# No state update after the last chunk of a sequence, and W_fc kept by row blocks, in a gated-linear-attention and MLP layer

**Profiler page.** The page is one execution under the profiler, slowest core; times in us unless marked ns, Lnnn a source line. Parts: engine busy times, 40 slices in busy tenths (PEclk is TensorE's granted clock), DMA queues, the critical chain, the costliest instruction groups (busy, mean ns, idle before and its releaser), DMA issues.

```text
span 2038.1 us, 32083 instructions; the slowest of 8 cores (2033.3 to 2038.1 us)
## 1 busy us (share of the span) xinstructions
PE 1992.2 (98%) x9776; PEld 902.9 (44%) x9776; DVE 882.8 (43%) x1435; ACT 772.1 (38%) x1267; POOL 536.9 (26%) x739
## 2 busy tenths in 40 slices
PE   5999999999999999999999999999999999999998
PEld 2444444444444444444444444444444444444443
DVE  2567777878767777755102212320321222013202
ACT  3567655666656766630312203004012031040130
POOL 3322233322222223333700050230500501404200
PEclk9999999999999999999999999999999999999999
DMA  9956564657545454578347066173380560651631
GB/s 155 171 151 185 160 176 114 163 167 195 169 138 148 124 134 137 163 187 210 118 116 194 1 158 152 32 178 102 78 201 32 135 176 4 173 134 48 180 104 62
DMA packets 186675, 276.50 MB, mean 136 GB/s; under 512 B 111392, under 2 KB 128032, under 8 KB 183008
## 3 DMA queue, kind: packets, MB, share of 16 engines
q1 hardware_dynamic: 182608, 253.04, 45.3%
q0 software_dynamic: 3904, 21.40, 6.5%
HBM read 215.83 MB, written 54.53 MB: 133 GB/s over the span
## 4 chain that ended last, share of the span: by engine, by line
PE 93%; DVE 2%; DMA 2%; issue 1%; ACT 1%; DVEq 0%; POOL 0%; SPq 0%; POOLq 0%; ACTq 0%
PE r L757 22%; PE r L702 11%; PE r L538 10%; PE r L623 10%; PE r L598 9%; PE o L725 7%; PE r L725 7%; PE pt L725 3%; PE psc L725 3%; PE r L672 2%; PE o L651 2%; PE o L656 1%; PE o L739 1%; PE r L739 1%; PE r L529 1%
## 5 line engine op out<-in xcount | busy, mean ns | idle before, releaser
L864 ACT ACTIVATE mem<-r,cols 128x512 bf16<-128x512 f32 x256 | 199.3, 779 | 798.0 <-PE r L757 798.0
L757 PE MATMUL r<-mem,wts 128*128 128x512 bf16 x2048 | 443.5, 379 | 0.6 <-ACT mem L864 0.6
L757 PEld LDWEIGHTS r<-mem,wts 128*128 128x128 bf16 x2048 | 200.3, 98 | 242.4 <-issue 1.0
L473 POOL TENSOR_SCALAR lnc<-lnc 128x1 f32<-128x1 f32 x64 | 31.5, 492 | 832.2 <-DVE lnc L1016 734.0
L623 PE MATMUL r<-wts,mem 128*128 128x512 bf16 x1024 | 242.6, 380 | 2.6 <-DVE mem L897 1.6
L538 PE MATMUL r<-mem,wts 128*128 128x512 bf16 x1024 | 236.7, 385 | 5.8 <-DVE mem L889 3.9
L598 PE MATMUL r<-wts,mem 128*128 128x512 bf16 x1024 | 241.9, 379 | 0.0
L702 PE MATMUL r<-wts,mem 128*128 128x512 bf16 x1024 | 222.2, 379 | 0.0
L1035 DVE TENSOR_TENSOR mem<-r,mem 128x512 f32<-128x512 f32 x64 | 44.2, 690 | 375.5 <-PE r L702 375.5
L725 PE MATMUL r<-mem 128*128 128x512 bf16 x640 | 190.8, 379 | 0.8 <-DVE mem L1053 0.8
L725 PE MATMUL o<-mem 128*128 128x512 bf16 x640 | 190.7, 379 | 0.6 <-DVE mem L1053 0.6
(11 more groups left out here) (95 smaller groups left out, 2127.0 us busy)
## 6 DMA issues: line engine op xcount, KB each, us to landing
mem<-wpj_s SPq DMA_DIRECT2D x120, 512.0 KB, 4.4
mem<-WfcT SPq DMA_DIRECT2D x64, 512.0 KB, 5.1
mem<-WpjT SPq DMA_DIRECT2D x64, 512.0 KB, 4.2
og_s<-mem SPq DMA_DIRECT2D x128, 128.0 KB, 4.3
mem<-xin SPq DMA_DIRECT2D x32, 512.0 KB, 6.9
y<-mem SPq DMA_DIRECT2D x31, 512.0 KB, 5.8
mem<-Wo SPq DMA_DIRECT2D x16, 512.0 KB, 5.2
wfc_s<-mem SPq DMA_DIRECT2D x32, 256.0 KB, 3.4
```

The costliest lines, as they stand in the source:

```text
L757: mm = e.matmul(out=R[o % 2][:], lhsT=wfc[:, o * 1024 + k * 128:o * 1024 + (k + 1) * 128], rhs=x1T[:, k * 512:(k + 1) * 512], start=(k == ...
L864: e.activation(out=h1[:, o * 512:(o + 1) * 512], in_=R[o % 2][:], func=AF.Gelu, scale=col(C_SF), bias=col(C_BFC + o)).then_inc(s["ac_h"], 1)
```

**Starting point.**

| what | value |
|---|---|
| time, median of 3 runs | 2040.33 us (2039.12 to 2040.59) |
| the profiled execution | 2039.68 us, span of its slowest core 2038.1 us |
| spans of the 8 cores | 2033.3 to 2038.1 us |
| TensorE busy | 1992.2 us, 98% of the span |
| VectorE, ScalarE, GpSimd busy | 882.8, 772.1, 536.9 us |
| share of TensorE in the chain that ended last | 93% |
| granted TensorE clock, mean by core | 0.997 to 0.999 |

**Reference program.**

```python
# attention, per head (4 heads, dk 256, dv 512), L = 2048
def step(S, inp):
    q_c, k_c, v_c, g_c = inp
    b = jnp.cumsum(g_c, axis=2)
    b_last = b[:, :, -1:, :]
    q_g = q_c * jnp.exp(b) * scale
    k_intra = k_c * jnp.exp(-b)
    k_state = k_c * jnp.exp(b_last - b)
    scores = jnp.where(mask, q_g @ k_intra.T, 0.0)
    o = scores @ v_c + q_g @ S
    S_new = S * jnp.exp(b_last) + k_state.T @ v_c
    return S_new, o
x = layernorm(x + (rms(o) * silu(x @ Wg)) @ Wo)
# MLP: D 1024, FF 4096
def qat_lora_linear(x, W, b, A, B):
    return x @ fake_quant(W).T + b + 2 * (x @ A.T) @ B.T
x = layernorm(x + lin(gelu(lin(x, W_fc, ...)), W_proj, ...))
```

**Patch.**

`ends(g)` is true for the last chunk of a sequence (g = 51, 55, 59, 63, 115, 119, 123, 127). For these eight, GpSimd scales no keys, TensorE does neither the two transposes nor the two keys-and-values matmuls, and VectorE neither copies the transposes nor updates the state; `nst` counts the chunks that are left, and the waits are renumbered. Where a wait went by a state update that is gone, `state_read` finds the last reader of the PSUM buffer. W_fc lies in DRAM and SBUF as 8 row blocks of 4096 columns instead of 32 column blocks of 8 x 128, so a piece holds 1024 columns of one row block and its rank-16 part is two matmuls of 512 columns. The eight loads of the quantised W_fc each take 512 columns of all row blocks: 8 runs of 1 KB for each partition, where it was one run of 8 KB.

```diff
+def ends(g):
+    return g % 4 == 3 and g // 16 % 4 == 3
+
+def nst(g):
+    return sum(1 for i in range(g + 1) if not ends(i))
...
-                e.dma_start(out=wfc[:, i * 4096:(i + 1) * 4096],
-                            in_=wfc_s[:, i * 4096:(i + 1) * 4096]).then_inc(s["wf%d" % i], 16)
+                e.dma_start(out=wfc.rearrange("p (k n) -> p k n", k=8)[:, :, i * 512:(i + 1) * 512],
+                            in_=wfc_s.rearrange("p (k n) -> p k n", k=8)[:, :, i * 512:(i + 1) * 512]
+                            ).then_inc(s["wf%d" % i], 16)
...
-                if g + 1 < NS:
+                if g + 1 < NS and not ends(g + 1):
                     state_k(g + 1)
...
                 if fc:
-                    for k in range(4):
-                        for hf in range(2):
-                            r = 64 * hf
-                            mm = e.matmul(out=R[2 + hf][:, k * 128:(k + 1) * 128],
-                                          lhsT=lor[r:r + 16, (4 * hf + k) * 128:(4 * hf + k + 1) * 128],
-                                          rhs=lor[r:r + 16, 1024 + n * 128:1024 + (n + 1) * 128],
-                                          start=True, stop=True)
-                            if k == 3:
-                                mm.then_inc(s["pe_lo"], 1)
+                    k, b = n // 4, 1024 + n % 4 * 1024
+                    for hf in range(2):
+                        r = 64 * hf
+                        e.matmul(out=R[2 + hf][:], lhsT=lor[r:r + 16, k * 128:(k + 1) * 128],
+                                 rhs=lor[r:r + 16, b + hf * 512:b + (hf + 1) * 512],
+                                 start=True, stop=True).then_inc(s["pe_lo"], 1)
...
+            def state_read(d, g):
+                u, z = g - 1, g - 2
+                if u in QK_AT and u in GK_AT:
+                    e.wait_ge(s["ac_e"], 2 * GK_AT[u] + d + 1)
+                elif not ends(z):
+                    e.wait_ge(s["ve_st"], 2 * nst(z) - 1 + d)
+                elif quantised(u) is not None:
+                    e.wait_ge(s["ve_mg"], 2 * q_number(quantised(u)) + d + 1)
+                elif u in T1_AT and d == 0:
+                    e.wait_ge(s["ve_t1"], T1_AT[u] + 1)
+                else:
+                    state_read(d, u)
...
                     if pq is not None:
                         for hf in range(2):
-                            if u in GK_AT:
-                                e.wait_ge(s["ac_e"], 2 * GK_AT[u] + hf + 1)
-                            else:
-                                e.wait_ge(s["ve_st"], 2 * z + 1 + hf)
+                            state_read(hf, g)
                         lora(pq)
...
-                    e.wait_ge(s["gp_ks"], g + 1)
-                    if g >= 1:
-                        e.wait_ge(s["ve_kt"], g)
-                    for d in range(2):
-                        mm = e.transpose(out=pkt[:, d * 128:(d + 1) * 128],
-                                         in_=ks[g % 2][:, d * 128:(d + 1) * 128], identity=ident[:])
-                    mm.then_inc(s["pe_kt"], 1)
+                    if not ends(g):
+                        i = nst(g) - 1
+                        e.wait_ge(s["gp_ks"], i + 1)
+                        if i >= 1:
+                            e.wait_ge(s["ve_kt"], i)
+                        for d in range(2):
+                            mm = e.transpose(out=pkt[:, d * 128:(d + 1) * 128],
+                                             in_=ks[i % 2][:, d * 128:(d + 1) * 128], identity=ident[:])
+                        mm.then_inc(s["pe_kt"], 1)
...
-                    e.wait_ge(s["ve_kt"], u + 1)
-                    for d in range(2):
+                    if not ends(u):
+                        e.wait_ge(s["ve_kt"], nst(u))
+                    for d in range(0 if ends(u) else 2):
                         if pq is not None:
                             e.wait_ge(s["ve_mg"], 2 * q_number(pq) + d + 1)
...
                         else:
-                            e.wait_ge(s["ve_st"], 2 * u - 1 + d)
-                        e.matmul(out=R[2 + d][:], lhsT=kt[u % 2][:, d * 128:(d + 1) * 128], rhs=vt[u % 3],
+                            state_read(d, g)
+                        e.matmul(out=R[2 + d][:], lhsT=kt[(nst(u) - 1) % 2][:, d * 128:(d + 1) * 128], rhs=vt[u % 3],
                                  start=True, stop=True).then_inc(s["pe_kv"], 1)
...
-                        mm = e.matmul(out=R[o % 2][:], lhsT=wfc[:, o * 1024 + k * 128:o * 1024 + (k + 1) * 128],
+                        mm = e.matmul(out=R[o % 2][:], lhsT=wfc[:, k * 4096 + o * 128:k * 4096 + (o + 1) * 128],
...
-                if 0 <= u < NS:
+                if 0 <= u < NS and not ends(u):
                     tu, cu, hu = tch(u)
...
-        "WfcT": blocks(np.ascontiguousarray(v["L0_ffn_W_fc"].T), 128),
+        "WfcT": blocks(np.ascontiguousarray(v["L0_ffn_W_fc"].T), FF),
```

More of the change, by code:

```diff
@@ L347, in _ @@
                     e.wait_ge(s["pe_o"], 120)
-                    e.wait_ge(s["gp_ks"], 120)
+                    e.wait_ge(s["gp_ks"], nst(119))
                     load_x(0, (g - 122) // 2)
@@ L356, in _ @@
             e.wait_ge(s["pe_o"], NS)
-            e.wait_ge(s["gp_ks"], NS)
+            e.wait_ge(s["gp_ks"], nst(NS - 1))
             load_x(0, 1)
             load_x(0, 3)
-            e.wait_ge(s["pe_kv"], 2 * NS)
+            e.wait_ge(s["pe_kv"], 2 * nst(NS - 1))
             e.wait_ge(s["ve_og"], NS)
@@ L437, in state_k @@
                 e.wait_ge(s["ve_q"], 16 * t + 4 * h + 4)
-                if g >= 2:
-                    e.wait_ge(s["pe_kt"], g - 1)
+                i = nst(g) - 1
+                if i >= 2:
+                    e.wait_ge(s["pe_kt"], i - 1)
                 for oo in range(2):
@@ L442, in state_k @@
                     ce = C_EL + (t % 2) * 32 + o * 4 + c
-                    kk = e.tensor_scalar(out=ks[g % 2][:, oo * 128:(oo + 1) * 128],
+                    kk = e.tensor_scalar(out=ks[i % 2][:, oo * 128:(oo + 1) * 128],
                                          in0=ki[:, o * 512 + c * 128:o * 512 + (c + 1) * 128],
@@ L602, in _ @@
                     if g in T1_AT:
-                        e.wait_ge(s["ve_st"], 2 * z + 1)
+                        state_read(0, g)
                         low_rank(T1_AT[g])
@@ L606, in _ @@
                         for oo in range(2):
-                            e.wait_ge(s["ve_st"], 2 * z + 1 + oo)
+                            state_read(oo, g)
                             gate(GK_AT[g], oo)
@@ L647, in _ @@
                     if prev is not None:
-                        e.wait_ge(s["ve_st"], 2 * prev + 2)
+                        e.wait_ge(s["ve_st"], 2 * nst(prev))
                         for d in range(2):
@@ L665, in _ @@
                             e.wait_ge(s["ve_t1"], T1_AT[g] + 1)
-                        elif u in GK_AT and u in QK_AT:
-                            e.wait_ge(s["ac_e"], 2 * GK_AT[u] + d + 1)
                         elif u == 0:
@@ L682, in _ @@
                             for oo in range(2):
-                                e.wait_ge(s["ve_st"], 2 * u + 1 + oo)
+                                e.wait_ge(s["ve_st"], 2 * nst(u) - 1 + oo)
                                 gate(GK_AT[g], oo)
@@ L717, in proj @@
                             elif n < 2:
-                                e.wait_ge(s["ve_st"], 2 * NS - 1 + n)
+                                e.wait_ge(s["ve_st"], 2 * nst(NS - 1) - 1 + n)
                             elif n < 4:
@@ L721, in proj @@
                             else:
-                                e.wait_ge(s["ve_scm" if n == 4 else "ve_kt"], NS)
+                                e.wait_ge(s["ve_scm" if n == 4 else "ve_kt"], NS if n == 4 else nst(NS - 1))
                         if dh == 0 and j == 0:
@@ L789, in gate_out @@
                     if q >= 8:
-                        e.wait_ge(s["ve_st"], 2 * (4 * (q - 8) + 3) + 2)
+                        e.wait_ge(s["ve_st"], 2 * nst(4 * (q - 8) + 3))
                     e.activation(out=eq[i], in_=bb[oo], func=AF.Exp, scale=-1.0 / 16.0, bias=col(C_NLN16)
@@ L809, in _ @@
                     e.wait_ge(s["pe_v"], g + 1)
-                    if g >= 3:
-                        e.wait_ge(s["pe_kv"], 2 * (g - 3) + 2)
+                    if g >= 3 and ends(g - 3):
+                        e.wait_ge(s["pe_o"], g - 2)
+                    elif g >= 3:
+                        e.wait_ge(s["pe_kv"], 2 * nst(g - 3))
                     e.activation(out=vt[g % 3], in_=R[0][:], func=AF.Copy, bias=0.0).then_inc(s["ac_v"], 1)
@@ L895, in k_out @@
                 if oo == 0 and q >= 4:
-                    e.wait_ge(s["gp_ks"], 4 * (q - 4) + 4)
+                    e.wait_ge(s["gp_ks"], nst(4 * (q - 4) + 3))
                 e.tensor_tensor(out=ki[:, o * 512:(o + 1) * 512], in0=R[oo][:], in1=ek[2 * (q % 2) + oo],
@@ L970, in _ @@
                     e.tensor_mul(scm[g % 4], psc[:, 0:128], mskT[:]).then_inc(s["ve_scm"], 1)
```

(8 more changed lines are left out.)

**Estimate beforehand.** The prediction took TensorE to bound the kernel where the change acts. Its terms, 4.3 us of removed work, 0.3 us for W_fc's rank-16 part and 1.4 us of waits, summed to 6.0 us: 2034.3 us, from 2031.0 to 2037.0 us.

**Effect.** New time over old: 0.9984, so close to no change.

| | before | changed |
|---|---|---|
| time, median of 13 runs each | 2040.33 us (from 2037.71) | 2036.68 us (from 2034.52) |
| ratio | | 0.9984, 95% interval 0.9976 to 0.9992: 3.3 us less, between 1.6 and 4.9 |
| profiled execution; slowest core's span | 2039.68; 2038.1 us | 2034.72; 2033.1 us |
| TensorE busy | 1992.2 us | 1987.2 us |

A forecast was written before the change was run, and what follows sets the result against it.

The forecast's parts named there:

- the term of 1.4 us for waits that would go: Merge waits before chunk 59's keys-and-values matmuls go, and VectorE is earlier for the next merges: 1.4 us for all.
- The other two terms: Transposes and keys-and-values matmuls removed from eight chunks, 4.3 us; rank-16 part of W_fc as longer matmuls, about 0.3 us.
- TensorE work counts one for one: TensorE time taken out of a step shortens the span equally: eight chunks at 0.54 us, 4.3 us.
- steps nearly without a gap: Where the change acts, TensorE's steps follow each other nearly without a gap; it holds 93% of the chain of waits.
- The rank-16 part gains 0.3 us: W_fc's 32 pieces, busy 12.7 us as eight short matmuls, gain about 0.3 us; W_proj's two long ones take 12.4 us.
- The strongest way to the other side, slow loads of W_fc: Short runs make eight W_fc loads come at 12 us each; TensorE stalls some 15 us, 2049 us; chance of slower 0.06.

**Why the prediction was half right.**

The main cause of the measured gain is the TensorE work of the eight last chunks, 0.54 us each, 4.3 us in all: with the chunks changed and W_fc left as before the kernel had the same ratio, 0.9984, as with the whole change. What failed is the term of 1.4 us for waits that would go: in steps 53 to 77 (of 128, one for each chunk and head) the merges that TensorE waits for come at the pace of the weight pieces' buffers, and in step 77 after a transfer that holds VectorE; these steps held 9.2 us of waits before and 9.8 us after. The change took the kernel to 0.9984 of its time, 3.3 us less (1.6 to 4.9), where 6.0 us were forecast. The other two terms, 4.6 us, lie within that interval.

- **TensorE work counts one for one: right, where TensorE sets the pace.** The forecast took 0.11 us for a pair of transposes and 0.43 us for a pair of keys-and-values matmuls, 4.3 us for eight chunks. Steps 45 to 52 lost 0.54 us and steps 116 to 127 lost 1.99 us, which is what was taken out there. Its premise, steps nearly without a gap, did not hold for the three last chunks in steps 53 to 77, where waits took 9.2 of 188.3 us.
- **The rank-16 part gains 0.3 us: right in size, and not to be seen.** Its matmuls were busy for 12.4 us instead of 12.7; alone, with the new loads, the change of W_fc left the mean span of the cores at 2033.96 us against 2034.24. Eight matmuls of 128 columns stream as many columns as two of 512, and both forms alternate between two groups of rows: in the traces eight of 128 columns on 16 rows move the next matmul by 0.33 us, a pair of 512 columns on 16 rows by 0.32 us and a pair on 128 rows by 0.43 us, so the two groups overlapped in part in either form. The Trainium skill's page "TensorE: Matmul & The Clock Gate", Part 3, says that matmuls on different row groups run concurrently; the trace agrees in part, since 0.32 us lies between the 0.43 us of two in turn and the 0.22 us of one.
- **1.4 us of waits go: wrong, and this step broke the sum.** The forecast saw TensorE idle for a merge before a matmul of chunk 59, which goes, and took it that a less busy VectorE would merge earlier. That idle time did go: step 60 went from 5.69 to 4.83 us, 0.86 us for 0.43 us of work. But step 61 went from 13.18 to 13.49 us, and steps 64 and 65 in the same way from 5.46 to 4.75 and from 13.01 to 13.76 us; steps 56 and 57, together 18.63 and then 18.11 us, won less than 0.1 us beyond the work. Two more kernels, without and with the change, left 19 of the 32 pieces of W_proj out of its maximum, so that they were neither loaded nor reduced; taking their quickest cores, 179.17 and 177.38 us, as the cost of steps 53 to 77 without waits, the waits there, with what a lower clock after them cost, were 9.2 us before and 9.8 us after, 4.6 and 4.9 us of them in step 77. The merge did not come late because VectorE was busy: in the changed kernel VectorE idled 1.33 us before the merge of step 61 for a quantised piece, whose load, 4.88 us, could start only when a buffer had been reduced. With 17 reduces put back on VectorE and no second loads, TensorE waited for no merge there. Step 77 is another case: VectorE was held 4.48 us by the transfer that exchanges the scale of W_proj, by the timeline alone.
- **Whether work was given back too is open.** With those 19 pieces left out, the kernels without and with the change differed by 4.56 us from step 45 to the end, against 4.6 us of removed work, and by 1.76 us in steps 53 to 77. With all pieces they differed by 3.7 and 1.14 us, but with the chunks alone changed by 4.30 and 1.86 us, against 4.3 and 1.6 us of work; these four differences have standard errors of 0.6 to 0.7 us. The timed mean spans give 4.7 us (standard error 0.2) without those pieces, and 3.2 us (0.4) with all of them and the chunks alone changed, 1.1 us short of the work. So the timed runs point to about 1 us lost to the pacing, and the traces neither show nor exclude it.
- **The strongest way to the other side, slow loads of W_fc, did not come.** A 1 MB block landed in 14.5 us instead of 10.9 and six issues took 18.80 us instead of 3.94, but from the output projections to the end it was 1117.07 us against 1117.08: the output projections before the first MLP matmul, 55 us, gave the loads time enough.

The error could be seen beforehand: in the trace of the kernel before, VectorE sat idle for 1.88 us ahead of the merge that the forecast counted on, waiting for the quantising, and ScalarE had been idle for 2.37 us, waiting for the load. The merge was late for a load, and not for other work of VectorE.

**What to carry to other kernels.**

Before a wait is counted as won, follow it back past the engine that ended it: if a buffer's turn (load, use, release) stands at its head, less work on the waiting engine can simply move the wait to the next step, as in steps 60 and 61 here. Work taken out of the bounding engine counts in full in stretches without waits and may not in stretches with them, so cost a change stretch by stretch. Fewer, longer matmuls with the same columns gained 0.01 us a piece here, where the short ones already followed each other without a gap.

**What the runs showed of the hardware.**

Loads with runs of 1 KB on both sides landed in 14.5 us for 1 MB (15.0 and 12.2 us in the traces with the new layout alone and with the old layout in the changed kernel), against 10.9 us with runs of 8 KB in the kernel before. These are medians of eight loads that spread from 6.6 to 20.8 us, so the part of the runs in the landing time is uncertain. The time to issue six of them is plain: 18.80 and 17.93 us in the two traces with runs of 1 KB, 3.94 and 4.68 us in the two with runs of 8 KB. The Trainium skill's page "DMA: Bandwidth & Descriptors", Specifications, gives 512 B as the least transfer at line rate; the runs of 1 KB are above it, and the traces neither confirm nor refute it, since the landing times overlap; the longer issue is what they add.

In or just after the wait at step 77 the granted clock of TensorE fell on some cores, so that such a wait costs more than its own length. The kernel before on core 5, after a wait of 3.25 us, and the changed kernel on core 3, after one of 3.1 us (stretch, length, busy us of PE, PEld, DVE, ACT and POOL, granted clock, DMA share, GB/s):

```profile
578.00:586.00 8.00, 7.99 (x24) 2.91 (x24) 3.99 (x8) 0.76 (x2) 0.00 (x0) 0.62 0.39 115
```

```profile
576.00:582.00 6.00, 5.42 (x18) 2.13 (x19) 3.96 (x8) 0.98 (x2) 0.74 (x2) 0.72 0.51 153
```

The granted clock was 0.62 and 0.72 of full speed, a mix of 2.4 and 1.2 GHz. Before, step 77 took 16.4 us or more on the five cores where the clock fell there, and 15.4 us on the other three; it takes 12.1 us without a wait.
